# Spreading the experts' weights by broadcasting DMAs instead of TensorE matmuls in a mixture-of-experts transformer block

**Trace summary.** One profiled execution on the slowest core, in us unless ns is written; L12 is line 12 of the kernel. 1 busy time (PEld: TensorE's weight loads), 2 busy tenths in 40 slices (PEclk: granted clock), 3 DMA queues, 4 the chain that ended last, 5 costly groups with the idle time before them and its releaser, 6 DMA issues. The chain is left out here.

```text
span 913.8 us, 19720 instructions; the slowest of 8 cores (904.5 to 913.8 us)
## 1 busy us (share of the span) xinstructions
PE 854.0 (93%) x7481; PEld 541.0 (59%) x7481; DVE 693.5 (76%) x1483; ACT 513.9 (56%) x669; POOL 453.1 (50%) x613
## 2 busy tenths in 40 slices
PE   4999999999979999999999999999998899999996
PEld 4999999788833333333333333333333677787775
DVE  4777665789997899999999999999994554344323
ACT  3544444788712677788878877777774222322221
POOL 4348322467757455576787765555421433223223
PEclk9999999999989999999999999999999799999998
DMA  7755552397642343233321222212101000000000
GB/s 190 223 177 194 180 174 70 129 325 292 268 162 84 106 133 104 103 128 133 134 70 60 77 82 82 83 49 74 48 7 48 0 1 1 1 1 1 24 1 24
DMA packets 26509, 92.41 MB, mean 101 GB/s; under 512 B 3632, under 2 KB 5808, under 8 KB 26288
## 3 DMA queue, kind: packets, MB, share of 16 engines
q1 hardware_dynamic: 26416, 91.14, 29.8%
HBM read 59.68 MB, written 27.26 MB: 95 GB/s over the span
## 5 line engine op out<-in xcount | busy, mean ns | idle before, releaser
L1124 DVE TENSOR_REDUCE neg_max<-pS 128x2 f32<-128x512 f32 x512 | 333.9, 683 | 20.4 <-PE pS L934 6.2
L1068 ACT ACTIVATE probs<-pST,exp_scale 128x1024 f32<-128x1024 f32 x256 | 279.6, 1118 | 103.8 <-PE pST L961 103.5
L995 PE MATMUL pO<-probs,V 128*32 128x256 f32 x2048 | 163.2, 391 | 1.1 <-ACT ot L1075 1.1
L1357 POOL TENSOR_TENSOR prod_lo<-raw,prod_hi 128x512 fp32r<-128x512 f32 x36 | 46.2, 1282 | 128.6 <-ACT prod_hi L1428 128.6
L934 PE MATMUL pS<-K 128*128 128x256 bf16 x508 | 98.8, 276 | 9.8 <-DVE neg_max L1124 6.5
L913 PE MATMUL pS<-K,Q 32*128 32x256 bf16 x516 | 100.6, 272 | 7.9 <-DVE neg_max L1124 2.0
L961 PE MATMUL pST<-qT,K 32*128 32x256 bf16 x1024 | 100.1, 272 | 0.0
L913 PEld LDWEIGHTS pS<-K,Q 32*128 32x128 bf16 x516 | 30.1, 92 | 106.2 <-DVE neg_max L1124 64.9
L1765 DVE TENSOR_TENSOR K<-K,pC 128x512 f32<-128x512 f32 x32 | 22.0, 687 | 89.4 <-PE pC L1540 89.3
L1444 ACT ACTIVATE K<-pG 128x512 f32<-128x512 f32 x36 | 21.5, 598 | 116.3 <-PE pG L1527 116.3
L275 POOL TENSOR_TENSOR gray_lo<-gray,gray_hi 128x516 fp32r<-128x516 f32 x32 | 41.7, 1303 | 82.2 <-ACT gray_hi L314 82.2
(11 more groups left out here) (290 smaller groups left out, 1926.8 us busy)
## 6 DMA issues: line engine op xcount, KB each, us to landing
xin<-x SPq DMA_DIRECT2D x32, 768.0 KB, 4.3
raw<-qkv_scratch SPq DMA_DIRECT2D x32, 768.0 KB, 4.5
qkv_scratch<-qk SPq DMA_DIRECT2D x16, 1024.0 KB, 5.0
qkv_scratch<-vt SPq DMA_DIRECT2D x16, 512.0 KB, 3.4
K<-Q SPq DMA_DIRECT2D x64, 64.0 KB, 2.0
gate_raw<-gate_t SPq DMA_DIRECT2D x4, 576.0 KB, 5.4
up_raw<-up_t SPq DMA_DIRECT2D x4, 576.0 KB, 5.6
down_raw<-down_t SPq DMA_DIRECT2D x4, 576.0 KB, 5.5
```

The source lines that it names most:

```text
L995: last = nc.tensor.matmul(pO[32 * j:32 * j + 32, g % 2, :], V[r][:, kt, 8 * (g // 2) + 2 * j + g % 2, :], pr_[g % 2][:, j, kt, :], start=( ...
L1068: nc.scalar.activation(pr_[g % 2][:, 2 * h2:2 * h2 + 2, :, :], pST[h2][:, :, :, :], ACT.Exp, scale=esc[:, 0:1]).then_inc(s_exp, 1)
L1124: nc.vector.tensor_reduce(nm[n % 2][:, :, h], pS[c % 2][:, :, :], AXX, ALU.max, negate=True).then_inc(s_red, 1)
L1357: nc.gpsimd.tensor_tensor(pl[q % 3][:, :], prod[q % 2][:, :], ph[q % 3][:, :].bitcast(F32), ALU.subtract).then_inc(s_plo, 1)
```

**Timings so far.**

| | before |
|---|---|
| median of 3 runs | 915.2 us (914.32 to 915.66) |
| the profiled execution | 915.53 us, span of the slowest core 913.8 us |
| spans of the cores | 904.5 to 913.8 us |
| granted TensorE clock, by core | 0.980 to 0.986 |
| PE busy | 854.0 us (93%), 7,481 matmuls |
| DVE, ACT, POOL busy | 693.5, 513.9, 453.1 us |
| matmuls into pC from `pick` | 32, 386 ns each |
| VectorE's products with pC (L1765) | 32, 687 ns each |
| DMA | 92.41 MB |

**Computes.**

```python
scores = jax.nn.sigmoid(x2d @ router_weight.T)
...
tw = jnp.take_along_axis(scores, tidx, axis=1)
tw = tw / (jnp.sum(tw, axis=-1, keepdims=True) + 1e-20)
tw = tw * SCALE
...
g = jnp.einsum('th,eih->tei', x, gate_w)          # 16 experts, I = 128, H = 256
u = jnp.einsum('th,eih->tei', x, up_w)
h = jax.nn.silu(g) * u
yo = jnp.einsum('tei,ehi->teh', h, down_w)
combine = zeros((T, E)).at[arange(T)[:, None], tidx].add(tw)   # 4 of 16 are not zero
routed = jnp.einsum('te,teh->th', combine, yo)
shared = _mlp(...)                                 # two more experts, weight 1
```

**Modification.** The weights stay in one fp32 part. For each chunk `cT` (16 x 512 fp32) is stored to a scratch in memory, and for each expert one DMA reads its row of 2 KB and writes it to all 128 partitions of one of two SBUF buffers. The first two experts of the first chunk still get their row by a matmul, now in fp32, with a column of the identity as selector. The three-part split and `pick` go; the weights of the second chunk are computed one expert earlier; GpSimd's quantization for the second chunk moves ahead of the loop.

```diff
+    ws = nc.dram_tensor("expert_weights_scratch", (OCH, E, CH), F32).ap()
-            pick = sb("pick", [3 * E, E, P], BF16)
+            spread = [sb(f"weight_of_expert{a}", [P, CH]) for a in range(2)]
-            cT = [raw_place[1][0:3 * E, 2 * CH + a * CH // 2:2 * CH + (a + 1) * CH // 2].bitcast(BF16) for a in range(2)]
+            cT = raw_place[1][0:E, 2 * CH:3 * CH]
+            FIRST = 2
 # sync engine
+                    for n in range(OCH):
+                        sp.wait_ge(s_cTs, n + 1)
+                        sp.dma_start(ws[n], cT).then_inc(s_ws, 16)
+                        sp.wait_ge(s_ws, 16 * n + 16)
+                        for i in range(E):
+                            k = n * E + i
+                            if k < FIRST:
+                                continue
+                            if k >= FIRST + 2:
+                                sp.wait_ge(s_t1, k - 1)
+                            sp.dma_start(spread[k % 2][:, :], ws[n, i:i + 1, :].broadcast_to([P, CH])).then_inc(s_spread[k % 2], 16)
+                            if n > 0 and i in (5, 6):
+                                store(n - 1, i - 5)
+                    for h in range(2):
+                        store(OCH - 1, h)
 # GpSimd
-                    pick_parts()
                     for n in range(1, OCH):
+                        quant(n)
                         bases(n)
...
-                                if i == 1:
-                                    quant(n + 1)
 # TensorE
                     def combT(n):
-                        wait_apart(pe, s_cb, n * 3 + 3, s_tick)
+                        pe.wait_ge(s_cb, n + 1)
                         for t in range(NT):
-                            last = nc.tensor.transpose(pXb[0:3 * E, ...], cpart[:, t, :, :]..., identb[:, :])
+                            last = nc.tensor.transpose(pX[0:E, t * P:t * P + P], comb[:, t, :], ident[:, :])
-                    def spread(n, i):
-                        c = n * E + i - SHARED
-                        pe.wait_ge(s_cTs, n + 1)
...
-                            pe.wait_ge(s_t1, c)
-                        nc.tensor.matmul(pC[:, :], pick[:, ORDER[i], :], cT[n % 2][:, :], start=True, stop=True).then_inc(s_C, 1)
+                    def spread_first(k):
+                        pe.wait_ge(s_cTs, 1)
+                        if k > 0:
+                            pe.wait_ge(s_t1, k)
+                        nc.tensor.matmul(pI[:, :], ident[0:E, k:k + 1].broadcast_to([E, P]), cT, start=True, stop=True).then_inc(s_pt, 1)
...
-                            if i >= SHARED:
-                                spread(n, i)
+                            if SHARED <= q < SHARED + FIRST:
+                                spread_first(q - SHARED)
...
-                            if n > 0 and i == 1:
+                            if n > 0 and i == 0:
                                 combT(n)
 # VectorE
                     def weights(n, c):
+                        dve.wait_ge(s_cT, n)
...
-                        (x 2.5, then the split into three bf16 parts: 7 operations)
+                        nc.vector.scalar_tensor_tensor(comb[:, :, :], comb[:, :, :], 2.5, wsum..., ALU.mult, ALU.mult).then_inc(s_cb, 1)
                     def combT(n):
                         dve.wait_ge(s_cT, n + 1)
-                        nc.vector.tensor_copy(cT[n % 2][:, :], pXb[0:3 * E, 0:CH]).then_inc(s_cTs, 1)
+                        nc.vector.tensor_copy(cT, pX[0:E, :]).then_inc(s_cTs, 1)
...
-                                dve.wait_ge(s_C, k)
-                                nc.vector.tensor_tensor(sc_[q % 2][:, :], sl[q % 2][:, :], pC[:, :], ALU.mult).then_inc(s_t1, 1)
+                                if k <= FIRST:
+                                    w = pI
+                                    dve.wait_ge(s_pt, 1 + k)
+                                else:
+                                    w = spread[(k - 1) % 2]
+                                    dve.wait_ge(s_spread[(k - 1) % 2], 16 * ((k + 1 - FIRST) // 2))
+                                nc.vector.tensor_tensor(sc_[q % 2][:, :], sl[q % 2][:, :], w[:, :], ALU.mult).then_inc(s_t1, 1)
...
                                 if i == 0:
-                                    weights(n, c)
-                                    c.close()
+                                    combT(n)
                                 if i == 1:
-                                    combT(n)
...
+                                if i == 17:
+                                    weights(n + 1, c)
+                                    c.close()
```

More of the change, by code:

```diff
@@ L705, in flat @@
             return t[:, :, :].rearrange("p a b -> p (a b)")
-        s_sl, s_whi, s_wlo = sem("ffn_staged"), sem("split_hi"), sem("split_lo")
+        s_sl, s_whi, s_ws = sem("ffn_staged"), sem("split_hi"), sem("expert_weights_stored")
         PIECES = 4
@@ L892, in _ @@
                             nc.gpsimd.tensor_tensor(flat(lo)[:, cols], flat(raw_)[:, cols], flat(hi).bitcast(F32)[:, cols],
-                                                    ALU.subtract).then_inc(s_wlo, 1)
+                                                    ALU.subtract)
                 @block.tensor
@@ L1250, in build @@
             mhalf = sb("minus_half", [P, NT])
-            cpart = sb("combine_parts", [P, NT, 3, E], BF16)
-            crest = sb("combine_rest", [P, NT, E])
             ph = [sb(f"prod_hi{a}", [P, CH], F32R) for a in range(3)]
@@ L1256, in build @@
             pU = [ps(f"pU{a}", [P, CH]) for a in range(2)]
-            pC = ps("pC", [P, CH])
+            pI = ps("pI", [P, CH])
             pA = [ps(f"pA{a}", [P, 2, C]) for a in range(2)]
@@ L1280, in build @@
             s_own, s_eb, s_base = sem("own_edges_loaded"), sem("e_bias_loaded"), sem("edges_with_bias")
-            s_ext2, s_osc, s_psc, s_cst, s_pick = (sem(n) for n in ("attn_ext_ready", "attn_scales", "proj_scales", "ffn_consts", "pick_parts"))
+            s_ext2, s_osc, s_psc, s_cst = (sem(n) for n in ("attn_ext_ready", "attn_scales", "proj_scales", "ffn_consts"))
+            s_spread = [sem(f"weights_spread{a}") for a in range(2)]
             s_extT2, s_rows2, s_all2 = (sem(n) for n in ("attn_ext_T", "attn_ext_rows", "attn_ext_reduced"))
@@ L1289, in build @@
                 "router_done", "scores_ready", "combine_ready", "combine_T_done", "combine_T_ready", "route_chain"))
-            (s_G, s_U, s_C, s_silu, s_t1, s_prod, s_dn, s_dn0, s_y2, s_mv2, s_rs2, s_yo, s_bn, s_bn2) = (sem(n) for n in (
-                "gate_done", "up_done", "spread_done", "silu_ready", "silu_combined", "prod_ready", "down_done", "half_done", "y_ready",
+            (s_G, s_U, s_silu, s_t1, s_prod, s_dn, s_dn0, s_y2, s_mv2, s_rs2, s_yo, s_bn, s_bn2) = (sem(n) for n in (
+                "gate_done", "up_done", "silu_ready", "silu_combined", "prod_ready", "down_done", "half_done", "y_ready",
                 "ln2_mv_ready", "ln2_rstd_ready", "out_ready", "ln_chain", "ln2_chain"))
@@ L1303, in _, with store @@
                     sp.dma_start(eb[:, :], e_bias.rearrange("(o n) -> o n", o=1).broadcast_to([P, E])).then_inc(s_eb, 16)
+                    def store(n, h):
+                        sp.wait_ge(s_yo, n * NT + HT * (h + 1))
+                        sp.dma_start(out.rearrange("b (t p) c -> p (b t) c", p=P)[:, n * NT + HT * h:n * NT + HT * (h + 1), :],
+                                     yo[:, HT * h:HT * (h + 1), :]).then_inc(s_out[h], 16)
                     for n in range(OCH):
[L1305 to L1308, removed]
+                        sp.wait_ge(s_cTs, n + 1)
[12 more added lines that the diff above has]
+                        store(OCH - 1, h)
                     for h in range(2):
@@ L1341, in quant @@
                         nc.gpsimd.tensor_scalar(oq[:, :, :], attn_own[:, tiles, :], 1.0, -MAGIC, ALU.mult, ALU.add).then_inc(s_oq, 1)
[L1343 to L1349, removed]
                     def low(q):
@@ L1414, in score @@
                         if n > 0:
-                            act.wait_ge(s_cb, n * 3)
+                            act.wait_ge(s_cb, n)
                         nc.scalar.activation(sg[:, :, :], pX[:, 0:NT * E].rearrange("p (t e) -> p t e", e=E), ACT.Sigmoid).then_inc(s_sig, 1)
@@ L1509, in combT @@
                     def combT(n):
-                        wait_apart(pe, s_cb, n * 3 + 3, s_tick)
+                        pe.wait_ge(s_cb, n + 1)
                         for t in range(NT):
-                            last = nc.tensor.transpose(pXb[0:3 * E, t * P:t * P + P], cpart[:, t, :, :].rearrange("p a e -> p (a e)"), identb[:, :])
+                            last = nc.tensor.transpose(pX[0:E, t * P:t * P + P], comb[:, t, :], ident[:, :])
                         last.then_inc(s_cT, 1)
@@ L1529, in gate_up @@
                             last.then_inc(done, 1)
-                    def spread(n, i):
-                        c = n * E + i - SHARED
```

(22 more changed lines are left out.)

**Effect.** The edit saved 1.4% of the run time.

| | before | after |
|---|---|---|
| median | 914.97 us (914.32 to 915.66) | 902.63 us (fast runs 901.17 to 903.5) |
| ratio | | 0.986, 95% interval 0.984 to 0.9879 |
| profiled execution | 915.53 us, span 913.8 us | 903.5 us, span 901.8 us |
| PE busy in the slowest core | 854.0 us | 843.0 us |
| first gate matmul to the end, mean of the 8 cores | 190.7 us | 177.7 us |

The last three rows come from the chain of waits of each core. Two executions of the changed kernel, at 917.23 and 936.11 us, ran with two and four cores at a lower clock and are not part of the ratio, but the first is part of the median, which is 901.77 us without it.

The account below looks back on a forecast made before the run. The prediction took TensorE to bound the kernel, running the expert loop back to back. Its terms, -15.6 - 0.9 + 1.5 + 1.0 = -14.0 us, took 915.2 to 901.2 us, range 898.5 to 905.5.

Parts of the forecast that it names:

- What bounds the loop: Expert loop: TensorE runs back to back, each spread costs it 0.52 us; 30 taken off give 15.6 us less.
- The tail: Behind the last up product: VectorE's multiply no longer waits for the last expert's spread, about 0.9 us less.
- No stall from the DMA: Expert loop: a 256 KB DMA per expert, landing in 2.2 to 5.3 us, has about 8.4 us until wanted.
- The strongest way to the other side: Expert loop: 128 partitions reading one row land in 9 us, iteration 4.85 us, time about 917 us; chance of slower 0.04.
- The start of the loop: First two spreads and the transposes ahead in fp32, plus a fp32 copy, while TensorE stands still: 1.5 us added.
- May give back another 1 us: Second chunk's weight transposes and layer norm chains have 0.5 us less per iteration to hide in: 1 us added.

**Why the prediction was right in its sum and wrong in two of its terms.**

The forecast was 901.2 us (898.5 to 905.5); 902.63 us was measured, 12.3 us less than before for 14.0 forecast (13.2 us less by the 901.77 us told with the result).

**What bounds the loop: right, and it is the main cause of the outcome.** The prediction held that TensorE runs the expert loop back to back and that each routed expert's spread costs it 0.52 us. After the change an iteration took 4.23 us for 4.73, in 29 iterations: 14.7 us. With a matmul of the same shape put back for each of the 30 experts, and nobody waiting for it, the iteration was 4.73 us again and the kernel 916.59 us, 1.0029 of the time before. So the gain comes from TensorE's time. VectorE had 89.3 us of waiting for spreads before and none after (it waits for SiLU now, 65.3 us), and that was worth no more than the tail and the end of one wait of TensorE, both told below.

**The tail: right.** The last expert's weight is there early, so its first product waits only for SiLU and its second only for up. The prediction said 0.9 us; from the last gate to the end it was 15.94 us before and 14.96 after, 0.98 less. This includes the last of the 30 spreads, which lies beside that path and was counted twice in the sum (15.6 where 29 iterations gave 14.7).

**No stall from the DMA: right.** The prediction set about 8.4 us of time against a landing of 2.2 to 5.3 us (two iterations less the product that frees the buffer are 7.8 us). A broadcast landed in 3.2 us (at most 4.8 in any core), and no product waited for one. Even with one buffer in place of two, which leaves 4.23 less the product's 0.70 = 3.5 us, the loop took just 1.4 us more. What the prediction did not see is that the product, which now reads two SBUF buffers, can take longer than its 0.69 us beside GpSimd's operation on the low part (1.73 us once in the slowest core); with two buffers this cost nothing on the chain. The strongest way to the other side, a landing of 9 us, was far off.

**The start of the loop: wrong, and it is the step that failed.** The prediction allowed 1.5 us, an estimate without a row, for two fp32 spreads, fp32 transposes and a fp32 copy; the iteration grew from 8.50 to 11.76 us, 3.3 us. It counted the work and not what the idle time around the work does to the clock. VectorE's steps leave TensorE idle twice, for 0.8 and 0.9 us, and the granted clock then fell from 1.00 to 0.50 until about 749 us, for twice as long as it had before the change. With seven filler matmuls in those two gaps, and all fp32 work kept, the clock stayed at 1.00, the iteration took 9.23 us and the one behind it 0.6 us less. With the two spreads in one bf16 pass and no fillers it took 9.20 us. So holding the clock gave back 2.5 of the 3.3 us. With the short bf16 passes the clock fell too, for half as long; why the fp32 chain is followed by the longer fall is not shown, and the two remedies were not tried together.

**"May give back another 1 us": wrong in sign.** The prediction feared that shorter iterations would uncover chains of the next chunk. The one wait of that kind before, 0.6 us of the transposes for the layer norm's low part, went away: that iteration took 4.96 us for 5.99, 1.03 less where its neighbours gained 0.5. With the spread's matmul put back on TensorE it took 5.15 us and had no such wait, so it was VectorE, done sooner without its waits for spreads, that ended it. Moving the transposes of the second chunk's weights cost 0.45 us in one iteration and gave 0.34 and 0.2 us beyond a spread back in the next two.

In sum, by the traces of the slowest cores: 3.4 at the start, -14.7 in 29 iterations, -0.5 for that wait of TensorE, -0.1 for the moved transposes and -1.0 at the tail make -12.9 us for -14.0 forecast. Two errors of opposite sign, 1.9 us at the start and 1.6 us for what was to be given back, nearly cancelled, which was luck; the double count of one spread makes up most of the difference.

**What to carry to other kernels.**

Where one engine runs back to back and a small operation of it only moves or copies data, a DMA with its landing time covered by a second buffer is worth the operation's whole cost in the stream, which is read as the difference of two iterations (0.51 us here) and not as its own duration (0.39). Before pricing a stretch in which TensorE waits in pieces, look at the granted clock behind it: the same instructions cost up to double there (the down product 2.86 us for 1.42), and seven filler matmuls in gaps that were waited out anyway gave back as much here (2.5 us) as cutting the fp32 passes (2.6 us). An operand moved from PSUM to SBUF can slow the operation that reads it beside GpSimd. A term without a row deserves the widest part of the range.

**What the runs showed of the hardware that was not expected.**

- Two idle gaps of TensorE of 0.8 and 0.9 us, 1.1 us of work apart, were followed by more than 4 us at a granted clock of 0.50; with the gaps filled it stayed at 1.00.
- VectorE's product of two SBUF buffers (128x512 fp32) takes 0.69 us alone and took 0.9 to 1.73 us beside GpSimd's operation on the low part (1.29 us), ending 0.54 us after it in the three cases read; with one operand in PSUM none of 32 took more than 0.69 us.
- One 512-column matmul of bf16 between fp32r ones costs 0.50 us of the stream: 0.32 us until the next matmul starts, and 0.2 us on the down product behind it (1.61 for 1.42 us).
- A DMA of one 2 KB row to 128 partitions lands in 3.0 us at best, 3.2 typically and 4.8 at most with two buffers, a store of the same 256 KB in 2.2 us; 128 reads of one row were no bottleneck of the 4.23 us iteration.
- A fall of the clock in an iteration 50 us later, which all cores have before and after the change, was missing in 4 to 7 of 8 cores when the start or the matmuls of the loop were changed (1.6 us each); this was not explained.
